# Two token lists built from one-hots: the column one-hots move from VectorE to GpSimd and ScalarE

## What was changed

The column one-hots leave VectorE. GpSimd subtracts in bulk: for 16 tiles (first list, two operations) or 8 tiles (second list, eight operations) at once it writes the distance between a column number and the tile's column, as f16. ScalarE squares that in place, then takes the maximum of zero and one minus it, which is 1 where the distance is 0 and 0 elsewhere. VectorE makes only the row one-hots, and the token's number, which multiplied the column one-hot, now multiplies the row one-hot in the same operation. The column numbers are computed ahead of the row numbers, one step after another. The second list has three column buffers instead of two, the first list two halves instead of one shared buffer. Two pairs of semaphores are merged to make room for the new ones; their waits stay the same in effect.

```diff
@@ -249,7 +249,7 @@
 
         routed = [R[:, 4 * e:4 * e + 4, :].rearrange("p t d -> p (t d)") for e in range(NE)]
         slot_row_hot = x_rows[:].rearrange("p u n -> p (u n)").bitcast(F16).rearrange("p (k n) -> p k n", k=16)
-        slot_col_hot = xT[:, 0, 0:8 * NT].bitcast(F16).rearrange("p (k n) -> p k n", k=16)
+        slot_col_hot = [xT[:, 0, 256 * j:256 * j + 256].bitcast(F16).rearrange("p (k n) -> p k n", k=16) for j in range(2)]
 
         onehot = hid[0:32].rearrange("p u f n -> p (u f n)")[:, 0:SEQ + P]
         dist_bias = hid[:].rearrange("p u f n -> p (u f n)")[:, 2048:2048 + SEQ + P]
@@ -286,7 +286,7 @@
         iota16, before16, ones16, mask16 = [small16[:, a:b] for a, b in ((0, 128), (128, 256), (256, 384), (384, 640))]
         row_hot = [rows512[:, u, :].bitcast(F16).rearrange("p (k n) -> p k n", k=8) for u in range(2)]
         block_hot = [x.rearrange("p u n -> p (u n)").bitcast(F16)[:, 0:8 * BLOCKS].rearrange("p (k n) -> p k n", k=8)
-                     for x in (ret[:], v_sb[:])]
+                     for x in (ret[:], v_sb[:], x_rows[:])]
         ended = rows512[:, 6:8, :].rearrange("p u n -> p (u n)")[:, 0:NE * BLOCKS].rearrange("p (b e) -> p b e", e=NE)
         expert_f = rows512[:, 7, 288:288 + BLOCKS]
         expert_of = rows512[:, 7, 360:360 + BLOCKS].bitcast(I32)
@@ -812,12 +814,13 @@
             pe.wait_ge(slots_ok, 1)
             for j in range(4):
                 t = nc.tensor.matmul(ps_t4[:, 8 * j:8 * j + 8], chosen[:, P * j:P * (j + 1)], part_hot, start=True, stop=True)
-            t.then_inc(slots_tp, 1)
+            t.then_inc(turned_ps, 1)
 
             for t in range(NT):
                 pe.wait_ge(slot_hot_ok, after(t))
+                pe.wait_ge(column_ok, t // 16 + 1)
                 half = NT * (t // 16)
-                nc.tensor.matmul(ps_fm[:, half:half + NT], slot_row_hot[:, t % 16, :], slot_col_hot[:, t % 16, :],
+                nc.tensor.matmul(ps_fm[:, half:half + NT], slot_row_hot[:, t % 16, :], slot_col_hot[t // 16][:, t % 16, :],
                                  start=t % 16 == 0, stop=t % 16 == 15).then_inc(slot_hot_used, 1)
 
 
@@ -963,7 +966,8 @@
 
             for i in range(2 * NT):
                 pe.wait_ge(hot_ok, after(i))
-                nc.tensor.matmul(ps_token[:, i // 16, :], row_hot[i // 8 % 2][:, i % 8, :], block_hot[i // 8 % 2][:, i % 8, :],
+                pe.wait_ge(column_ok, 2 + i // 8 + 1)
+                nc.tensor.matmul(ps_token[:, i // 16, :], row_hot[i // 8 % 2][:, i % 8, :], block_hot[i // 8 % 3][:, i % 8, :],
                                  start=i % 16 == 0, stop=i % 16 == 15).then_inc(hot_used, 1)
 
 
@@ -1114,6 +1118,14 @@
                             normalise(*x)
 
             nc.scalar.preload_act_table(ACT.Gelu_apprx_tanh)
+            def column_hot(n, hot):
+
+                act.wait_ge(distance_ok, n + 1)
+                nc.scalar.activation(hot, hot, ACT.Square).then_inc(square_ok, 1)
+                act.wait_ge(square_ok, n + 1)
+                nc.scalar.activation(hot, hot, ACT.Relu, bias=1.0, scale=-1.0).then_inc(column_ok, 1)
+            for j in range(2):
+                column_hot(j, slot_col_hot[j])
             def copy_routed(e):
                 act.wait_ge(routed_t, e + 1)
                 nc.scalar.activation(xT[:, e % 2, :], ps_t4[:, :], ACT.Identity, bias=moe_b[:, 0:1],
@@ -1207,6 +1219,8 @@
             act.wait_ge(shift_ok, NG)
             nc.scalar.activation(route[:, 3].rearrange("p t e -> p (t e)"), route[:, 2].rearrange("p t e -> p (t e)"),
                                  ACT.Exp).then_inc(exp_ok, 1)
+            for h in range(8):
+                column_hot(2 + h, block_hot[h % 3])
             def block_copy(h, k):
                 act.wait_ge(block_t, after(4 * h + k))
                 nc.scalar.activation(block_xT[:, k % 2, :], ps_bx, ACT.Copy).then_inc(block_T, 1)
@@ -1532,18 +1546,18 @@
             dve.wait_ge(count_ps, COUNTS * (NE - 1) + 1)
             step(nc.vector.tensor_tensor(col(8), ps_fm[:, 16:17], own_base, ALU.add))
             nc.vector.scalar_tensor_tensor(chosen, scan, col(8), chosen, ALU.add, ALU.mult).then_inc(slots_ok, 1)
-            dve.wait_ge(slots_tp, 1)
+            dve.wait_ge(turned_ps, 2)
             step(nc.vector.tensor_copy(slot_i.rearrange("p (q j) -> p q j", j=4),
                                        ps_t4[:, 0:32].rearrange("p (j q) -> p q j", q=8)))
-            for i, (x, y) in enumerate(((slot_row_i, row_f), (slot_col_i, col_f))):
-                step(nc.vector.tensor_scalar(x, slot_i, (P - 1, 7)[i], None, (ALU.bitwise_and, ALU.logical_shift_right)[i]))
-                step(nc.vector.tensor_copy(y, x))
+            step(nc.vector.tensor_scalar(slot_col_i, slot_i, 7, None, ALU.logical_shift_right))
+            nc.vector.tensor_copy(col_f, slot_col_i).then_inc(ids_ok, 1)
+            step(nc.vector.tensor_scalar(slot_row_i, slot_i, P - 1, None, ALU.bitwise_and))
+            step(nc.vector.tensor_copy(row_f, slot_row_i))
             for t in range(NT):
                 if t >= 16:
                     dve.wait_ge(slot_hot_used, after(t - 16))
-                nc.vector.tensor_scalar(slot_row_hot[:, t % 16, :], iota16, row_f[:, t:t + 1], None, ALU.is_equal)
-                nc.vector.tensor_scalar(slot_col_hot[:, t % 16, :], iota16[:, 0:NT], col_f[:, t:t + 1],
-                                        near_id[:, t:t + 1], ALU.is_equal, ALU.mult).then_inc(slot_hot_ok, 1)
+                nc.vector.tensor_scalar(slot_row_hot[:, t % 16, :], iota16, row_f[:, t:t + 1], near_id[:, t:t + 1],
+                                        ALU.is_equal, ALU.mult).then_inc(slot_hot_ok, 1)
             dve.wait_ge(slot_hot_used, after(NT - 1))
             near_token, far_token = [ps_fm[:, NT * j:NT * (j + 1)] for j in range(2)]
             step(nc.vector.tensor_scalar(row_f, far_token, 0.0, 16.0 * P, ALU.is_gt, ALU.mult))
@@ -1701,18 +1715,17 @@
                 step(nc.vector.tensor_tensor(by_tile(product), hot, by_expert(slot_of).rearrange("p e t -> p t e"), ALU.mult))
                 step(nc.vector.tensor_reduce(slot_f[:, NT * c:NT * (c + 1)], by_tile(product), AX.X, ALU.add))
             step(nc.vector.tensor_copy(top_slots, slot_f))
-            begin(nc.vector.tensor_scalar(row_i, top_slots, P - 1, None, ALU.bitwise_and))
             step(nc.vector.tensor_scalar(block_i, top_slots, 7, None, ALU.logical_shift_right))
-            begin(nc.vector.tensor_copy(slot_row, row_i))
-            step(nc.vector.tensor_copy(slot_block, block_i))
+            nc.vector.tensor_copy(slot_block, block_i).then_inc(ids_ok, 1)
+            step(nc.vector.tensor_scalar(row_i, top_slots, P - 1, None, ALU.bitwise_and))
+            step(nc.vector.tensor_copy(slot_row, row_i))
             dve.wait_ge(route_ok, 3)
             for i in range(2 * NT):
                 h, k = i // 8 % 2, i % 8
                 if i >= 16:
                     dve.wait_ge(hot_used, after(i - 16))
-                nc.vector.tensor_scalar(row_hot[h][:, k, :], iota16, slot_row[:, i:i + 1], None, ALU.is_equal)
-                nc.vector.tensor_scalar(block_hot[h][:, k, :], iota16[:, 0:BLOCKS], slot_block[:, i:i + 1],
-                                        near_id[:, i:i + 1], ALU.is_equal, ALU.mult).then_inc(hot_ok, 1)
+                nc.vector.tensor_scalar(row_hot[h][:, k, :], iota16, slot_row[:, i:i + 1], near_id[:, i:i + 1],
+                                        ALU.is_equal, ALU.mult).then_inc(hot_ok, 1)
 
             step(nc.vector.tensor_tensor(ended, block_ends.unsqueeze(1).to_broadcast([P, BLOCKS, NE]),
                                          iota[:, 0:BLOCKS].unsqueeze(2).to_broadcast([P, BLOCKS, NE]), ALU.is_le))
@@ -1866,6 +1879,11 @@
                         root(p + 2)
 
 
+            pool.wait_ge(ids_ok, 1)
+            for j in range(2):
+                nc.gpsimd.tensor_tensor(slot_col_hot[j], iota[:, 0:NT].unsqueeze(1).to_broadcast([P, 16, NT]),
+                                        col_f[:, 16 * j:16 * j + 16].unsqueeze(2).to_broadcast([P, 16, NT]),
+                                        ALU.subtract).then_inc(distance_ok, 1)
             pool.wait_ge(slots_ok, 2)
             pool.wait_ge(tokens_out, 16 * NG)
             pool.wait_ge(feat_added, NG)
@@ -1908,6 +1926,13 @@
                     ln_root(pool, 4, 2 * h + (LN_TOP + u), u)
 
 
+            pool.wait_ge(ids_ok, 2)
+            for h in range(8):
+                if h >= 3:
+                    pool.wait_ge(hot_used, after(8 * (h - 3) + 7))
+                nc.gpsimd.tensor_tensor(block_hot[h % 3], iota[:, 0:BLOCKS].unsqueeze(1).to_broadcast([P, 8, BLOCKS]),
+                                        slot_block[:, 8 * h:8 * h + 8].unsqueeze(2).to_broadcast([P, 8, BLOCKS]),
+                                        ALU.subtract).then_inc(distance_ok, 1)
             pool.wait_ge(tokens_ok, 1)
             for u in range(2):
                 pool.wait_ge(y_out[u], 16 * NG // 2)
...
```

(16 more changed lines are left out.)

## The program it belongs to

```python
x = x + retention(layernorm(x))           # two layers
x = x + balanced_experts(layernorm(x))    # 8 experts, each takes exactly T/8 tokens
x = x + laplacian_attention(layernorm(x))
x = x + top2_experts(layernorm(x))        # 8 experts, 2 for each token

# balanced_experts: each expert in turn takes its best C = T/8 tokens that are still free
_, idx = top_k(where(taken, -inf, scores[:, e]), C)
routed = feat[sort_by_expert].reshape(E, C, D)

# top2_experts
_, topi = top_k(score, 2)
out = sum over e of gate[:, e:e+1] * (relu(xf @ W1[e] + b1[e]) @ W2[e] + b2[e])
```

## Baseline

| | |
|---|---|
| median of 3 runs | 1205.75 us (1204.09 to 1205.82) |
| profiled execution: its own time, its span | 1204.24 us, 1202.5 us |
| busy: TensorE, VectorE, ScalarE, GpSimd | 721.0, 811.7, 523.9, 635.8 us |
| VectorE in the chain that ended last | 20% |
| GpSimd idle until the second list is there | 60.0 us |

### Its profile

The page is one execution under the profiler, slowest core; times in us unless marked ns, Lnnn a source line. Parts: engine busy times, 40 slices in busy tenths (PEclk is TensorE's granted clock), DMA queues, the critical chain, the costliest instruction groups (busy, mean ns, idle before and its releaser), DMA issues.

```text
span 1202.5 us, 15721 instructions
## 1 busy us (share of the span) xinstructions
PE 721.0 (60%) x3925; PEld 480.6 (40%) x3925; DVE 811.7 (68%) x2394; ACT 523.9 (44%) x1149; POOL 635.8 (53%) x652
## 2 busy tenths in 40 slices
PE   2558888887667410000149936777668457878880
PEld 1124444544344310000126724545534247777770
DVE  2899888898853428888840167999955975444445
ACT  3346766666546500000005315777645014444444
POOL 1899999999965400000047732444421027777770
PEclk9779999999978555555559969999789559999996
DMA  3876574563320150000051130000011001111118
GB/s 100 211 157 151 115 157 109 129 144 77 70 79 18 35 140 0 0 0 0 0 162 58 51 81 1 1 1 1 0 41 30 1 16 47 49 49 49 50 48 218
DMA packets 68283, 79.53 MB, mean 66 GB/s; under 512 B 7520, under 2 KB 42720, under 8 KB 68224
## 3 DMA queue, kind: packets, MB, share of 16 engines
q1 hardware_dynamic: 61568, 65.21, 21.9%
q0 software_dynamic: 6656, 13.64, 3.6%
HBM read 31.71 MB, written 13.57 MB: 38 GB/s over the span
## 4 chain that ended last, share of the span: by engine, by line
POOL 29%; issue 21%; DVE 20%; PE 18%; ACT 5%; DMA 5%; SPq 1%; DVEq 0%; POOLq 0%; ACTq 0%
POOL top_d L1926 5%; POOL x_rows L1916 5%; DVE hid L1614 4%; POOL decays L1822 4%; POOL arena L1813 3%; POOL arena L1822 3%; POOL norm_rs L1801 3%; POOL R L1826 3%; PE ps L924 3%; PE ps L838 2%; PE ps L855 2%; DMA x_rows<-y_d,decays 2%; PE ps L742 1%; PE ps L710 1%; PE ps L720 1%
## 5 line engine op out<-in xcount | busy, mean ns | idle before, releaser
L1875 POOL DMA_INDIRECT R<-tokens_d,routed_token x32 | 30.5, 954 | 205.2 <-DVE routed_token L1551 195.8
L1916 POOL DMA_INDIRECT x_rows<-y_d,decays x72 | 77.8, 1081 | 81.7 <-DVE decays L1728 60.0
L804 PE MATMUL ps<-digits,count 128*128 128x16 f16 x56 | 10.9, 195 | 140.4 <-DVE xT L1478 140.4
L1119 ACT ACTIVATE xT<-ps,vectors 128x512 f32<-128x512 f32 x8 | 6.2, 771 | 201.7 <-PE ps L830 201.7
L1331 DVE TENSOR_TENSOR_SCAN decay_rows<-ps,decay_rows,arena 128x512 f32<-128x512 f32 x64 | 81.2, 1270 | 15.5 <-POOL arena L1813 15.1
L1034 ACT ACTIVATE xn<-R,norm_nb,norm_rs 128x128 f32<-128x128 f32 x160 | 64.8, 481 | 57.3 <-POOL norm_nb L1805 56.9
L1900 POOL TENSOR_TENSOR hid<-hid 128x512 f32<-128x512 f32 (+3 forms) x48 | 47.9, 997 | 78.0 <-DVE hid L1614 49.5
L1614 DVE RECIPROCAL hid<-hid 128x512 f32<-128x512 f32 (+3 forms) x32 | 83.1, 2619 | 7.5 <-ACT hid L1169 7.2
L1331 DVE TENSOR_TENSOR_SCAN decay_rows<-ps,arena 128x512 f32<-128x512 f32 x64 | 77.4, 1209 | 13.9 <-POOL arena L1813 13.8
L1926 POOL DMA_INDIRECT top_d<-x_rows,decays x72 | 71.4, 992 | 28.9 <-issue 18.9
L1219 ACT ACTIVATE hid<-ps,k_slots 128x128 f32<-128x128 f32 x288 | 81.7, 373 | 2.6 <-PE ps L982 2.6
(11 more groups left out here) (268 smaller groups left out, 2028.7 us busy)
## 6 DMA issues: line engine op xcount, KB each, us to landing
moe_w<-v_sb SPq DMA_DIRECT2D x128, 256.0 KB, 4.9
X<-in_L_attn_x_dram SPq DMA_DIRECT2D x4, 512.0 KB, 5.7
moe_w<-in_L_ffn_w_dram SPq DMA_DIRECT2D x8, 256.0 KB, 4.9
moe_w<-in_L_ffn_w_dram SPq DMA_DIRECT2D x1, 2048.0 KB, 10.4
tokens_d<-xn SPq DMA_DIRECT2D x8, 256.0 KB, 2.3
decay_rows<-in_L_ffn_W_dram SPq DMA_DIRECT2D x1, 2048.0 KB, 10.3
R<-moe_d SPq DMA_DIRECT2D x4, 512.0 KB, 6.2
y_d<-xn SPq DMA_DIRECT2D x8, 256.0 KB, 2.3
```

The lines of the kernel that those rows point to most:

```text
L1916: nc.gpsimd.indirect_dma_start(out=block_x[:, b % 4, :], out_offset=None, in_=y_d, in_offset=bass.IndirectOffsetOnAxis(ap=token_of[:, b:b ...
```

## Forecast, written ahead of the run

VectorE was taken to bound both lists; 1191.8 us if GpSimd ran unseen, but its competing operations left nearly nothing, and edge overlap about 1.5 us of gain: 1204.2 us, range 1193 to 1208 us.

## On the chip

About level: a run takes 0.31% less time than it did.

| | before | after |
|---|---|---|
| median of 15 runs each, one chip | 1205.82 us | 1202.34 us |
| ratio after / before, 95% interval | | 0.9969 (0.9958 to 0.9980) |
| profiled execution: its own time, its span | 1204.24 us, 1202.5 us | 1203.99 us, 1201.9 us |
| first list: slot numbers copied until result read | 13.01 us | 10.01 us |
| second list: the same | 24.63 us | 22.45 us |

The kernel is faster by 0.31%, about 3.7 us by the ratio; the two medians lie 3.5 us apart. Of all executions told of here one was slow: one of the ten of the kernel with the subtractions on VectorE, further down, took 1422.43 us at a granted clock of 0.549, and counts in that kernel's median but not in its ratio.

The account below looks back on a forecast made before the run.

Parts of the forecast that it names:

- VectorE sets the pace of both lists: Both token lists: VectorE's one-hots set the pace, 0.358 us per pair in the first, 0.371 us in the second.
- ScalarE's passes lie beside the rest: Both lists: ScalarE's passes run beside the other work and need one start-up only.
- the remaining row operation takes 0.22 us: Both lists: with the second scalar a row operation takes 0.22 us, so VectorE alone needs 7.0 and 14.1 us.
- GpSimd's work would not run unseen beside it: Both lists: GpSimd's ten operations compete with VectorE's rows; if unseen, 4.5 + 9.7 us would go, giving 1191.8 us.
- the guess that VectorE's f16 operations: Row operations: 40 more f16 elements cost only 5 ns, so they read several at a time, a mode excluding GpSimd.
- The price of one subtraction: GpSimd's subtractions add 2 x 1.26 = 2.5 us to the first list, 8 x 1.42 = 11.4 us to the second.
- overlap at the edges: Both lists: some overlap of GpSimd's and VectorE's operations at the edges should leave about 1.5 us of gain.
- id steps: Steps that no longer overlap after the change: 0.2 us added.
- The sum: Both lists: 9.5 us for 11.5 and 25.5 for 23.8, plus 0.2 us: nearly nothing, with about 1.5 us left by overlap.
- The way to a slower kernel: VectorE loses 0.5 us at each of ten hand-overs, waiting for GpSimd, then matmuls: near 1209 us; chance of slower 0.18.

## Review

### Why the prediction was right on the whole, and where it was off

The main cause of the measured outcome: moving the column one-hots off VectorE shortened its work, but GpSimd's ten bulk subtractions stop VectorE's row operations while they run and take most of that back: by an estimate from these runs 8.7 of 13.8 us. In the changed kernel eight row one-hots and one subtraction take 2.69 us, of which the subtraction is 0.89 us: with every subtraction made twice the group took 3.58 us, the two lists 8.7 us more for ten more subtractions, and the kernel 1.0064 of the time of before instead of 0.9969. With the subtractions on VectorE itself, where they cost 0.67 us, the group took 2.44 us and no row operation was over 0.32 us (up to 1.21 us with GpSimd's).

- That VectorE sets the pace of both lists: right. TensorE's waits end with VectorE's one-hots in both traces, a column one-hot before the change, a row one-hot after it; the pairs of before took 0.358 and 0.371 us. After the change TensorE waits for ScalarE only before the first matmul of each list, so that ScalarE's passes lie beside the rest was right too.
- That the remaining row operation takes 0.22 us since it inherits the second scalar: right. With nothing beside them, eight started within 1.79 us (953.27 to 955.06 us in the trace), one every 0.223 us. Without stops 32 x (0.358 - 0.223) + 64 x (0.371 - 0.223) = 13.8 us would have gone. Less the 8.7 us that ten more subtractions cost when every one was made twice, 5.1 us are left, and the lists became 5.2 us shorter.
- That GpSimd's work would not run unseen beside it: right, and it is the step that mattered, since without it the forecast would have been near 1192 us. It was drawn from a two-input addition that took 4.10 us while GpSimd ran, and from the guess that VectorE's f16 operations, of which one with 40 elements more took only 5 ns longer, are of a form that clashes too. The guess held: rows beside a subtraction took up to 1.21 us instead of 0.30, and the same rows read as f32 from PSUM were never stretched. Whether it is the place or the type that does it was not separated. The Trainium skill says ("SBUF — State Buffer", Who interferes with whom) that GpSimd and VectorE's two-port modes exclude each other for a whole instruction; the trace agrees, with a cast of 0.20 us that took 1.14 us and ended 0.05 us after GpSimd's. It also says ("VectorE: DVE Perf Modes", Why PSUM operands drop a tier) that an operand in PSUM keeps VectorE out of those modes; the trace agrees, with one row from PSUM every 0.32 us and none above 0.43 beside GpSimd's subtractions.
- The price of one subtraction was the step that was off: charged at 1.42 us in the second list, it cost 0.89 us; in the first list, charged at 1.26 us, about 0.8 us (half of the 1.57 us that two more of them cost). It was scaled from GpSimd's f32 operation of 1.26 us on 512 elements to 1.42 us on 576. The new ones, with f16 results and repeated inputs, took 1.05 us on 512 and 1.15 us on 576. VectorE lost less than that: the row operation that waits ends 0.05 us after the subtraction, so by this estimate 0.25 us of its own 0.30 pass beside it. The forecast allowed 1.5 us in all for such overlap at the edges. Eight times 1.42 - 0.89 is 4.2 us: so the second list, forecast 1.7 us longer (25.5 us for 23.8) and 0.2 us more for its id steps, became 2.2 us shorter; the first, forecast 2 us shorter, became 3.0 us shorter.
- The sum: the forecast left about 1.5 us of gain, measured were 3.7 us (2.4 to 5.1 by the interval); 1204.2 us forecast, 1202.34 measured, within the range of 1193 to 1208. The lists alone gave 5.2 us, 3.7 us more than forecast, so that the time came out as near as it did is in part luck: some of that gain did not reach the end. The profiled executions show where time was lost behind the lists. The fourth gather of the first list took 6.76 us instead of 5.89, and 6.72 to 7.18 us in the three other kernels with the new column one-hots. In the router TensorE's clock rose later and fell earlier, so that 1.47 us of lead became 0.93 us of delay. With one profiled execution for each kernel it is not shown that the change does either.
- The way to a slower kernel, 0.5 us lost at each hand-over, did not come about: VectorE took up its rows within 0.1 us of a subtraction's end.

### What to carry to other kernels

Work that moves from VectorE to GpSimd is only taken away from VectorE if the two can run at once: here each subtraction of 1.15 us cost VectorE 0.89 us. Price it first as if GpSimd's time were VectorE's own, and look in the trace for operations that grow when the other engine is busy. Such a stop stands in no list of waits; it shows as a few members of a group that are far longer than the median (1.21 us against 0.30). If the same bulk operation is cheaper on VectorE (0.67 us here, against 0.89 us of stop), leave it there, and move only what ScalarE can do.

### What the runs showed of the hardware that was not expected

GpSimd's subtraction with f16 results and repeated f32 inputs took 1.05 us for 128x512, where its f32 multiplications and additions of that size took 1.27 us; which of the differences does it was not tried. In the first list:

```profile
L1884 POOL TENSOR_TENSOR xT<-dispatch,decays x2: 1046/1046/1047, 601.4 to 602.4; 128x512 f16<-128x512 f32 x2
```

A waiting row operation got in between two subtractions that followed each other at once: two rows took 2.18 us beside the second and third subtraction, and one ended behind each. The f32 addition with two SBUF inputs got no turn between three GpSimd operations and took 4.08 us instead of 0.66. And a slower operation that cannot be stopped can equal a faster one that is: rows read as f32 from PSUM, one every 0.32 us, made the second list in 22.37 us, rows from SBUF, one every 0.223 us plus the stops, in 22.45 us. In the first list, where only two subtractions stop 32 rows, the rows from PSUM lost: 12.42 us against 10.01.
